# A rebuilt order of loads, sums and stores in a linear layer with 32 quantised adapters

## What was changed

All of y (64 KB of a partition) is now in SBUF, and x is loaded straight into it, first of all, by four transfers on SyncE's queue; the small loads and the weights go to ScalarE's queue. The ring has five slots in place of eight, still of 1 MB. Blocks 0 to 3 are two units of 256 rows: partition p holds rows 2p and 2p+1 of a unit, so that a tile is one adapter, a transfer reads 8 KB in a row, and one VectorE instruction adds 2048 columns. Blocks 4 to 6 are loaded in whole rows and summed alternately into W and a second sum, odd. The last block alone comes in two halves. GpSimd adds the identity. WT and turn have two buffers, the next piece is turned before the last bank of a block is turned back, and every store is asked for after the last load. The scheduling loops are unrolled.

The diff, cut to its core:

```diff
-RING = 8
+RING = 5
...
-    MAIN_CUT = [(0, IN, SLOT // IN)]
-    TAIL_CUTS = [
-        [(0, IN // 2, 4), (IN // 2, IN // 2, 4)],
-        [(0, IN // 2, 4), (IN // 2, 3 * IN // 8, 4), (7 * IN // 8, IN // 8, 8)],
-    ]
-    MAIN_TILES = cut(MAIN_CUT, N)
...
+    units = [(u * 2 * P, 2) for u in range(PAIRED)] + [(b * P, 1) for b in range(2 * PAIRED, NB)]
+    LAST = len(units) - 1
+
+    blocks = [(u, j) for u, (_, r) in enumerate(units) for j in range(r)]
+
+    pieces = [(u, 0, IN) for u in range(LAST)] + [(LAST, 0, IN // 2), (LAST, IN // 2, IN // 2)]
+
+    turns = [(g, n) for g, (u, _, _) in enumerate(pieces) for n, (v, _) in enumerate(blocks) if u == v]
+
+    def per_tile(g):
+        u, _, kc = pieces[g]
+        return SLOT // (units[u][1] * kc)
+
+
+    tiles = [(g, i0, per_tile(g)) for g in range(len(pieces)) for i0 in range(0, N, per_tile(g))]
...
-        W = sb("W", [P, 2, IN])
-        odd = sb("odd", [P, IN // 2])
-        WT = sb("WT", [P, KT, P])
+        W = sb("W", [P, 2, SLOT])
+        odd = sb("odd", [P, IN])
+        WT = sb("WT", [P, 2, KT, P])
...
-        y = sb("y", [P, TT, MAIN, P])
+        y = sb("y", [P, TT, OUT])
...
+        def row_block(u, j, width):
+
+            row0, r = units[u]
+            return slice(row0 + j, row0 + (P - 1) * r + j + 1, r)
+
+        def y_bank(q, n):
+            u, j = blocks[n]
+            return y[:, q * QT:(q + 1) * QT, row_block(u, j, OUT)]
...
+            for i in range(TT // X_TILE):
+                sp.dma_start(y[:, i * X_TILE:(i + 1) * X_TILE, :], x_rows[:, i * X_TILE:(i + 1) * X_TILE, :]
+                             ).then_inc(x_loaded[i], 16)
+            for t, (g, i0, ni) in enumerate(tiles):
+                u, k0, kc = pieces[g]
+                row0, r = units[u]
+                if t >= RING:
+                    sp.wait_ge(summed, tile_used[t - RING])
+                if r == 1:
+                    src = wq[i0:i0 + ni, row0:row0 + P, k0:k0 + kc].rearrange("i p k -> p i k")
+                else:
+                    src = wq[i0:i0 + ni, row0:row0 + r * P, :].rearrange("i (p r) k -> p i (r k)", r=r)
+                sp.dma_start(tile_view(t), src).then_inc(tile_loaded[t % RING], 16)
...
+            def store(n0, n1):
+
+                sp.wait_ge(banks_free, n1 * Q)
+                sp.dma_start(out_rows[:, :, n0 * P:n1 * P], y[:, :, n0 * P:n1 * P]).then_inc(stored, 16)
+
+            store(0, 2 * PAIRED)
+            store(2 * PAIRED, NB - 1)
             for q in range(Q):
-                sp.wait_ge(banks_free, Q + (NB - 1) * Q + q + 1)
-                sp.dma_start(out_rows[:, q * QT:(q + 1) * QT, (NB - 1) * P:], y_bank(q, (NB - 1) % MAIN)
-                             ).then_inc(late_stored, 16)
-            sp.wait_ge(early_stored, 16)
-            sp.wait_ge(late_stored, 16 * (2 + Q))
+                sp.wait_ge(banks_free, (NB - 1) * Q + q + 1)
+                sp.dma_start(out_rows[:, q * QT:(q + 1) * QT, (NB - 1) * P:], y_bank(q, NB - 1)).then_inc(stored, 16)
+            sp.wait_ge(stored, 16 * (2 + Q))
...
+            pool.wait_ge(ident_ready, 1)
+            for u, (row0, r) in enumerate(units):
+                pool.wait_ge(weight_loaded[u % 2], 16 * (u // 2 + 1))
+                for j in range(r):
+                    cols = row_block(u, j, IN)
+                    diag = W[:, u % 2, j * IN + cols.start:j * IN + cols.stop:r]
+                    nc.gpsimd.tensor_tensor(diag, diag, ident[:, :], ALU.add).then_inc(resid_added, 1)
...
+            def sum_paired(g):
+
+                step = piece_begun[g]
+                for t, (h, i0, _) in enumerate(tiles):
+                    if h != g:
+                        continue
+                    dve.wait_ge(tile_loaded[t % RING], 16 * (t // RING + 1))
+                    dve.wait_ge(summed, step)
+                    nc.vector.scalar_tensor_tensor(
+                        out=w_part(g), in0=tile_view(t)[:, 0, :], scalar=coef[:, i0:i0 + 1], in1=w_part(g),
+                        op0=ALU.mult, op1=ALU.add).then_inc(summed, 1)
+                    step += 1
...
+            def sum_single(g):
+
+                kc = pieces[g][2]
+                step = piece_begun[g]
+                for t, (h, i0, ni) in enumerate(tiles):
+                    if h != g:
+                        continue
+                    dve.wait_ge(tile_loaded[t % RING], 16 * (t // RING + 1))
                     for i in range(i0, i0 + ni):
-                        ints = tile_view(g % RING, kc, ni)[:, i - i0, :]
-                        dve.wait_ge(summed, step - 1 if i else step)
+                        ints = tile_view(t)[:, i - i0, :]
+                        dve.wait_ge(summed, max(step - 1, piece_begun[g]))
                         if i == 1:
                             nc.vector.tensor_scalar(odd[:, 0:kc], ints, coef[:, i:i + 1], None,
                                                     ALU.mult).then_inc(summed, 1)
                         else:
-                            add_to = odd[:, 0:kc] if i % 2 else part
+                            to = odd[:, 0:kc] if i % 2 else w_part(g)
                             nc.vector.scalar_tensor_tensor(
-                                out=add_to, in0=ints, scalar=coef[:, i:i + 1], in1=add_to,
+                                out=to, in0=ints, scalar=coef[:, i:i + 1], in1=to,
                                 op0=ALU.mult, op1=ALU.add).then_inc(summed, 1)
                         step += 1
-                    if i0 + ni == N:
-                        dve.wait_ge(summed, step)
-                        nc.vector.tensor_tensor(part, part, odd[:, 0:kc], ALU.add).then_inc(summed, 1)
-                        step += 1
-
-            for n in range(TAIL):
-                sum_tail_block(n)
-
-            dve.wait_ge(early_stored, 16)
+                dve.wait_ge(summed, step)
+                nc.vector.tensor_tensor(w_part(g), w_part(g), odd[:, 0:kc], ALU.add).then_inc(summed, 1)
...
+            for g, (u, _, _) in enumerate(pieces):
+                dve.wait_ge(resid_added, sum(r for _, r in units[:u + 1]))
+                if alternates(g):
+                    sum_single(g)
+                else:
+                    sum_paired(g)
...
+            def turn_w(m):
+                g, n = turns[m]
+                u, k0, kc = pieces[g]
+                j = blocks[n][1]
+                pe.wait_ge(summed, piece_whole[g])
+                if m >= 2:
+                    pe.wait_ge(WT_ready, m - 1)
+                for k in range(k0 // P, (k0 + kc) // P):
+                    mm = nc.tensor.transpose(turn[:, m % 2, k * P:(k + 1) * P],
+                                             W[:, u % 2, j * IN + k * P:j * IN + (k + 1) * P], ident[:, :])
+                mm.then_inc(w_turned, 1)
...
+            def turn_next(m):
+
+                g, n = turns[m]
+                if m + 1 < len(turns) and turns[m + 1][0] != g:
+                    for m1 in range(m + 1, len(turns)):
+                        if turns[m1][0] == g + 1:
+                            turn_w(m1)
+
+            for m in range(len(turns)):
+                if turns[m][0] == 0:
+                    turn_w(m)
+            for m, (g, n) in enumerate(turns):
+                u, k0, kc = pieces[g]
+                first, last = k0 == 0, k0 + kc == IN
+                pe.wait_ge(WT_ready, m + 1)
+                if m == 0:
+                    pe.wait_ge(b_taken, 1)
+                for q in range(Q):
+                    if first and n:
+                        pe.wait_ge(banks_free, (n - 1) * Q + q + 1)
+                    for k in range(k0 // P, (k0 + kc) // P):
+                        mm = nc.tensor.matmul(acc[:, q, :], WT[:, m % 2, k, :], xT[:, k, q * BANK:(q + 1) * BANK],
+                                              start=(k == 0), stop=(k == KT - 1))
+                    if last:
+                        mm.then_inc(bank_done, 1)
+                        if q:
+                            turn_back(q - 1, n)
+                turn_next(m)
+                if last:
+                    turn_back(Q - 1, n)
...
+            load_weight(0)
+            load_weight(1)
...
+            def take_w(m):
+                g, n = turns[m]
+                u, k0, kc = pieces[g]
+                act.wait_ge(w_turned, m + 1)
+                nc.scalar.activation(WT[:, m % 2, k0 // P:(k0 + kc) // P, :],
+                                     turn[:, m % 2, k0:k0 + kc].rearrange("k (j p) -> k j p", p=P),
+                                     ACT.Identity, bias=zp_sum[:, 0:1]).then_inc(WT_ready, 1)
+
+                if k0 + kc == IN and (n + 1 == NB or blocks[n + 1][0] != u) and u + 2 <= LAST:
+                    load_weight(u + 2)
...
+            for m in range(len(turns)):
+                if turns[m][0] == 0:
+                    take_w(m)
+            for m, (g, n) in enumerate(turns):
+                u, k0, kc = pieces[g]
+                if k0 + kc == IN:
+                    take_product(0, n)
```

(209 more changed lines are left out.)

25 lines of the change are left out of this document (5 added, 20 removed).

## What the kernel has to compute

```python
# x (32, 64, 1024) f32; wq (32, 1024, 1024) int32, values 0 to 63; scale, wscale, bscale, zp (32,)
dW = einsum('i,ijk->jk', scale * wscale, wq.astype(f32)) + dot(scale, zp.astype(f32))
W  = weight + dW                                   # (1024 out, 1024 in)
b  = bias + einsum('i,ij->j', scale * bscale, bq.astype(f32)) + dot(scale, zp.astype(f32))
return x + einsum('bsi,oi->bso', x, W) + b
```

## The kernel as it stood

| what | value |
|---|---|
| time, median of 3 runs | 420.16 us (417.9 to 420.74) |
| span of the profiled execution | 418.5 us |
| VectorE busy | 345.6 us (83%) |
| TensorE matmul busy | 299.6 us (72%) |
| ScalarE busy | 64.0 us (15%) |
| read from HBM / written | 146.99 MB / 8.39 MB |
| moved by the DMA queues, mean rate | 155.49 MB, 372 GB/s |

### Its profile

The page is one execution under the profiler, slowest core; times in us unless marked ns, Lnnn a source line. Parts: engine busy times, 40 slices in busy tenths (PEclk is TensorE's granted clock), DMA queues, the critical chain, the costliest instruction groups (busy, mean ns, idle before and its releaser), DMA issues.

```text
span 418.5 us, 2999 instructions
## 1 busy us (share of the span) xinstructions
PE 299.6 (72%) x848; PEld 154.4 (37%) x848; DVE 345.6 (83%) x375; ACT 64.0 (15%) x97; POOL 0.7 (0%) x6
## 2 busy tenths in 40 slices
PE   0351451699849984997399929992999855969594
PEld 0351451544424432443244424441444422434242
DVE  0766846789999999999999999995686889897942
ACT  0130330401210121012101210121011200220002
POOL 0000000000000000000000000000000000000000
PEclk9997666889968995999589968996799995989899
DMA  4999999999999999999999999999999999999798
GB/s 161 390 406 418 426 400 418 410 409 409 409 409 410 409 410 408 410 410 409 411 408 410 410 409 411 409 408 347 352 318 318 340 327 379 332 279 265 161 352 280
DMA packets 57835, 155.49 MB, mean 372 GB/s; under 512 B 3009, under 2 KB 17345, under 8 KB 57314
## 3 DMA queue, kind: packets, MB, share of 16 engines
q1 hardware_dynamic: 56962, 152.24, 97.1%
q10 hardware_dynamic: 864, 3.15, 2.0%
HBM read 146.99 MB, written 8.39 MB: 371 GB/s over the span
## 4 chain that ended last, share of the span: by engine, by line
DVE 50%; DMA 34%; PE 8%; issue 3%; SPq 2%; ACT 1%; DVEq 0%
DVE W L275 46%; DMA ring<-_itok_Bx4096x_dram 26%; DMA y<-in_x_dram 8%; PE turn L340 4%; PE acc L366 4%; DVE W L307 2%; DVE odd L307 1%; SPq L169 1%; PE acc L349 0%; DVE W L313 0%; DVE W L267 0%; SPq L190 0%; ACT xT L392 0%; ACT WT L401 0%; SPq L191 0%
## 5 line engine op out<-in xcount | busy, mean ns | idle before, releaser
L275 DVE SCALAR_TENSOR_TENSOR W<-ring,coef,W 128x1024 f32<-128x1024 int32 x192 | 246.7, 1285 | 23.5 <-DMA ring<-_itok_Bx4096x_dram 16.8
L366 PE MATMUL acc<-xT,WT 128*128 128x512 f32 x512 | 244.8, 636 | 14.6 <-ACT WT L401 14.6
L366 PEld LDWEIGHTS acc<-xT,WT 128*128 128x128 f32 x512 | 102.6, 205 | 140.0 <-issue 134.8
L307 DVE SCALAR_TENSOR_TENSOR W<-ring,coef,W 128x512 f32<-128x512 int32 (+2 forms) x80 | 51.2, 641 | 21.8 <-DMA ring<-_itok_Bx4096x_dram 21.3
L410 ACT ACTIVATE yT<-acc,b_now 128x512 f32<-128x512 f32 x32 | 22.0, 687 | 184.8 <-PE acc L366 184.7
L340 PE MATMUL turn<-ident,y 128*128 128x128 f32 x128 | 24.1, 373 | 36.3 <-DMA y<-in_x_dram 36.1
L307 DVE SCALAR_TENSOR_TENSOR odd<-ring,coef,odd 128x512 f32<-128x512 int32 (+2 forms) x75 | 47.9, 639 | 0.0
L358 PE MATMUL turn<-ident,W 128*128 128x128 f32 x64 | 14.1, 382 | 46.1 <-DVE W L275 30.6
L340 PEld LDWEIGHTS turn<-ident,y 128*128 128x128 f32 x128 | 22.8, 202 | 37.4 <-DMA y<-in_x_dram 29.1
L358 PEld LDWEIGHTS turn<-ident,W 128*128 128x128 f32 x64 | 10.8, 197 | 49.7 <-DVE W L275 33.4
L401 ACT ACTIVATE WT<-turn,zp_sum 128x1024 f32<-128x1024 f32 (+3 forms) x11 | 9.7, 882 | 99.7 <-PE turn L358 99.7
(11 more groups left out here) (15 smaller groups left out, 9.5 us busy)
## 6 DMA issues: line engine op xcount, KB each, us to landing
ring<-_itok_Bx4096x_dram SPq DMA_DIRECT2D x120, 1024.0 KB, 17.1
y<-in_x_dram SPq DMA_DIRECT2D x4, 2048.0 KB, 9.8
ring<-_itok_Bx4096x_dram SPq DMA_DIRECT2D x8, 768.0 KB, 15.9
out_dram<-y SPq DMA_DIRECT2D x1, 4096.0 KB, 19.5
W<-in_L_cond_weight_dram ACTq DMA_DIRECT2D x6, 512.0 KB, 6.9
out_dram<-y SPq DMA_DIRECT2D x1, 2048.0 KB, 21.1
ring<-_itok_Bx4096x_dram SPq DMA_DIRECT2D x4, 512.0 KB, 12.1
W<-in_L_cond_weight_dram SPq DMA_DIRECT2D x2, 512.0 KB, 8.9
```

Of the source, the lines that this page charges most:

```text
L275: nc.vector.scalar_tensor_tensor(out=part, in0=tile_view(s, kc, ni)[:, i, :], scalar=coef[:, i0 + i:i0 + i + 1], in1=part, op0=ALU.mult, o ...
L307: nc.vector.scalar_tensor_tensor(out=add_to, in0=ints, scalar=coef[:, i:i + 1], in1=add_to, op0=ALU.mult, op1=ALU.add).then_inc(summed, 1)
L366: mm = nc.tensor.matmul(acc[:, q, :], WT[:, k, :], xT[:, k, q * BANK:(q + 1) * BANK], start=(k == 0), stop=(k == KT - 1))
```

## On the chip

New time over old: 0.945, so faster.

The changed kernel takes 395.44 us (median of 4 runs, 394.72 to 396.15) against 419.03 us for the kernel before on the same chip: a ratio of 0.945, 95% interval 0.941 to 0.950, or 23.6 us less. The profiled execution spans 394.0 us, where that of before spans 418.5.

What follows compares the result with a forecast made beforehand. Transfers were taken to bound the kernel: loads to 363.5 us, then stores of 18 and 4 us and 2 us of completion, a span near 388, plus 1.7 us between median and span: 390 us, range 382 to 402.

Steps and rivals of the forecast that it cites:

- That transfers bound the body, not VectorE: Body: transfers at 410 GB/s set the pace, 40.9 us a block, with VectorE's additions almost level at 41.1 us.
- The rival that the forecast named: Body: VectorE, idle until x has landed, paces eight blocks of 41.1 us from 28 us on, 425 us; slower 0.02.
- The last load near 363.5 us: End of loading: first bytes, x, weights, seven blocks and the slower last block sum to a last landing near 363.5 us.
- the assumed 410 GB/s: Loads of x, weights and the first seven blocks: all at 410 GB/s, the seven blocks taking 286.4 us.
- taken at 378 GB/s: Last block: its 16.8 MB load at 378 GB/s, the rate of half rows between 340 and 360 us, taking 44.4 us.
- the full rate after 2 us: Start: 2 us until the first bytes, then x and weights at 410 GB/s, 20.5 and 10.2 us.
- What sets the end: End: stores and their completion follow the last load to a span near 388, with the computing tail beneath them.
- 18 us of stores: Behind the last load: 7.3 MB of stores at 402 GB/s take 18 us.
- 4 us for the last 1 MB: End of the stores: the last 1 MB at 254 GB/s takes 4 us.
- 2 us of completion: Very end: completion of the last 1 MB of stores takes 2 us.
- the computing tail: After the last load: 3 us of additions, 2 us of turning, 7 us of products and the last turning back, done near 379.
- sixteen matmuls at 0.45 us: Computing tail: sixteen products at 0.45 us each (3.60 us for eight) take 7 us.

## Looking back

### Why the prediction was right, and where a term was off

The forecast was 390 us (382 to 402), clearly faster; 395.4 us were measured.

**The main cause.** The kernel is bound by its transfers, and the change lets the stream of loads run longer runs without stores in it. Above all block 6, which before was loaded in half rows (runs of 2 KB) with a 2 MB store ahead of its tiles, went from 60.2 to 42.2 us. With both put back in the changed kernel the time rises from 395.4 to 412.5 us: 17.1 of the 23.6 us gained. The store alone costs 4.5 us, the half rows alone 8.4. Pairing the first four blocks (runs of 8 KB, 422 GB/s in place of 410) is worth 4.7 us more: without it the kernel takes 400.1 us. These two edits were not undone in one kernel; if they add, 1.8 us remain for everything else, the start included.

**That transfers bound the body, not VectorE: right for the changed kernel, level in the kernel before.** By the forecast a block took 41.1 us of additions against 40.9 us of transfer, so the profile alone left room for the other answer. Before, the additions ran from 119 us to the end of block 5 without a wait for a tile, 42.5 us a block, with the DMA engines full as well. Blocks 4 and 5 of the changed kernel, summed alternately, leave VectorE waiting for tiles, and block 5 takes 42.5 us all the same: there a faster VectorE alone gained nothing. The changed kernel starts its sums at 34 us and still waits for tiles in every stage. Loading x behind five tiles, so that it starts 8 us earlier, saves nothing (396.6 us). The rival that the forecast named, VectorE pacing everything to 425 us, did not come about.

**The last load near 363.5 us: 4 us too early.** The last tile was awaited until 367.6. Errors partly cancelled. The paired blocks ran at 422 instead of the assumed 410 GB/s (4.7 us less). The last block, taken at 378 GB/s, ran at 354 (3 us more). The first 34 us moved 12.5 MB, where the full rate after 2 us would make 13.1 (1.6 us more). And the forecast let the stores begin behind the last load, but by then 148.1 MB had been moved, where the kernel reads 147.0 in all: about 1 MB of the stores ran beside the last tiles, by estimate 3 us at the rate there. About 1 us more lies in blocks 4 to 6, at 407 to 409 GB/s, and in the small loads. Rows of the changed kernel, to 34 us and to the last tile:

```profile
0.00:34.00 34.00, 19.93 (x144) 17.62 (x144) 1.74 (x7) 17.28 (x18) 1.58 (x8) 0.96 0.93 367
...
0.00:367.60 367.60, 249.68 (x792) 129.87 (x793) 313.22 (x230) 59.32 (x82) 7.98 (x14) 0.86 1.01 403
```

The 378 came from a stretch of 20 us of the kernel before that held its half rows at their best; over a whole block of half rows the runs show 354 and 355.

**What sets the end: the step that failed.** The forecast let 18 us of stores, 4 us for the last 1 MB and 2 us of completion follow the last load, to a span of 388, and put the computing tail beneath them, done near 379. It is the other way round, by a small margin. With the 7.3 MB of stores left out the queue moved nothing from 368 to 380 us, and the time fell by 1.2 us only (394.3); TensorE then had no wait for sums left, and its products alone ran to the end. The computing chain ended at 391, 12 us later than forecast: 4 us because the last load was late, 9 us because its products took 16.4 us in place of 7, and about 1 us less in the smaller steps. The forecast counted sixteen matmuls at 0.45 us, 7 us. The program has sixteen calls there, but the trace shows two records for each: the page counts 512 in this line where the program has 8 x 8 x 4 = 256. So the last half block holds 32 of them, and from the first product at 372.6 to the end of the last at 389.0 passed 16.4 us, two turnings back among them. That each of these calls leaves two records could be read from the page before.

**That the total came near is in part luck.** From the last load to the end the forecast had 24.5 us and the trace has 26.4, but what was added up, stores, is not what filled the time. Nor do the rows that the forecast names show its 2 us of completion; the four small stores at the end landed 2.3 us after they were asked for, and 2.8 us passed from the last copy to the end.

**The slower clock added about 1.6 us.** TensorE had waited 1.6 us for the last sums, and its next sixteen records took 8.70 us, with a granted clock of 0.57 from 372 to 376 us. In the kernel without the big stores it came to the same work without a wait for the sums, at 1.00, and they took 7.13 us. By the Trainium skill, "TensorE: Matmul & The Clock Gate", Part 1, the clock passes at half or full rate (1.2 or 2.4 GHz) by how busy the engine has been of late; these rows agree, 0.57 being a mean over both levels (0.50 from 373 to 375 us, 1.00 after 376).

**The price of the better order is in the tail.** The kernel before ended 14.6 us after its last sum, the changed one 22.9 us, since half a block of products is left instead of an eighth. In turn block 7 loads in 48.2 us instead of 55.1. The two nearly cancel, by the traces; the cut of the last block was not tried by itself.

### What to carry to other kernels

- Where the transfers run full from end to end, look at the rate of each stage beside the length of its runs in memory, and at what else stands in the queue. A cut made so that computing can begin early can cost transfer time in every block it is applied to: in the last block but one it cost 8.4 us and nothing came back for it. Whether it pays in the last block was not tried here.
- Stores that nothing waits for belong behind the last load if a computing tail runs there anyway: 2 MB cost 4.5 us among the loads, while leaving out 7.3 MB behind the last saved 1.2 us.
- Before expecting much from relieving one part at the end, look how long the next one waits for it: TensorE had waited 1.6 us for the last sums, and leaving out 7.3 MB of stores gave back 1.2 us.
- Sum the tail twice, once for the queue and once for the chain of instructions, and count records of the page, not calls of the program.

### What was not expected of the hardware

- The rate of the loads depends on the run length between 2 and 8 KB, while the DMA share stays at about 1.0: 422 GB/s with runs of 8 KB, 409 with 4 KB, 354 to 355 over a block with 2 KB. The Trainium skill, "DMA: Bandwidth & Descriptors", Specifications, has 512 B as the least transfer for line rate; here loads of 2 KB runs are 13% below those of 4 KB, and the measurement decides.
- A store of 2 MB in runs of 1 KB took the same time, 16.2 and 16.4 us from issue to landing, whether tiles of whole or of half rows followed. But half-row tiles moved at 337 GB/s over the block behind such a store and at 355 without it, while whole-row tiles kept 408; the cause is open.
- The slower clock followed short waits of TensorE. With 1.2 us of waiting ahead of the last turning (x loaded behind the tiles) the sixteen records after it took 8.83 us, with 1.6 us (the changed kernel) 8.70, and with 8.5 us (block 6 in half rows) not much more, 9.08. With a wait of 0.6 us (the early store alone) or none (no big stores) they took 7.13 us. Each time another 0.8 us passed between the turning and the records.
